# Layer 2's x of tiles 0 to 13 transposed by VectorE in 32x32 blocks, after a trip through DRAM

## The edit

Tile pairs 0 to 6 of the next layer's x are stored to DRAM, loaded back with each 32-row quadrant of columns on its own partitions into `resid` (free in layer 1), and transposed in 32x32 blocks by VectorE into `yT`. Pair 7 is still transposed by TensorE. Columns of x go to partitions as 2p + k in place of 128k + p, in both layers, and the weights are loaded to match. VectorE's loop over steps 6 to 13 of layer 1 is written out.

```diff
-    w_dram = W.rearrange("l (k p) c -> l p k c", p=P)
+    w_dram = W.rearrange("l (p k) c -> l p k c", k=K)
+    x_next = nc.dram_tensor("x_next", [N, D], F32, kind="Internal").ap()
+    x_next_dram = x_next.rearrange("(u t p) c -> u p t c", t=2, p=P)
+    x_next_quads = x_next.rearrange("(u n r) (q c) -> u q r n c", u=U, r=BLK, q=A)
+    BY_PE = [list(range(U)), list(range(U - 1, U))]
...
+        def xT_part(l, u):
+            if u in BY_PE[l]:
+                return by_k(tp[:, u % 2, :]).rearrange("p k (t i) -> p k t i", t=2)
+            return yT[:, 2 * u:2 * u + 2, :, :].rearrange("p t k i -> p k t i")
+        x_quads = resid[:, :, :].rearrange("p t c -> p (t c)")
...  (SyncE)
+            def store_x(pair):
+                sp.wait_ge(x_next_ready, 2 * pair + 2)
+                sp.dma_start(x_next_dram[pair], x_next_pairs[:, pair, :, :]).then_inc(x_next_stored, 16)
+
+            def load_x_quads(pair):
+                sp.wait_ge(x_next_stored, 16 * pair + 16)
+                if not (isinstance(pair, int) and pair == 0):
+                    sp.wait_ge(x_blocks_ready, 2 * pair)
+                for q in range(A):
+                    sp.dma_start(x_quads[q * BLK:(q + 1) * BLK, :].rearrange("r (n c) -> r n c", c=2 * BLK),
+                                 x_next_quads[pair, q]).then_inc(x_quads_moved, 16)
...
                     for b in range(2):
                         move_quadrants(l, 2 * u + b, b)
+                        if not last:
+                            (load_x_quads if b else store_x)(u - 2)
                         load_adj(2 * u + b + 2, b)
...
+                        if s == T - 1:
+                            load_x_quads(U - 3)
+                        store_x(U - 3 if s == T - 2 else U - 2)
                         load_adj(s + 2 - T, s % 2)
+                if not last:
+                    load_x_quads(U - 2)
...  (ScalarE)
             def keys_round(l, u):
-                act.wait_ge(xT_ready, l * U + u + 1)
-                nc.scalar.copy(keys_hi[:, :, pair_cols(u)], by_k(tp[:, u % 2, :])).then_inc(keys_hi_ready, 1)
+                if u in BY_PE[l]:
+                    act.wait_ge(xT_ready, xT_count(l, u))
+                else:
+                    act.wait_ge(x_blocks_ready, x_blocks(l, u))
+                if l > 0 and u == 0:
+                    act.wait_ge(scores_ready, C * l * T)
+                nc.scalar.copy(keys_part(keys_hi, u), xT_part(l, u)).then_inc(keys_hi_ready, 1)
...
-                    for u in range(2, 6):
-                        keys_round(l + 1, u)
+                    keys_round(l + 1, 2)
+                    keys_round(l + 1, 3)
                     step(l, T + 1, 1, split_next=False, scoring=False)
                     store_y(l + 1, 0)
+                    keys_round(l + 1, 4)
+                    keys_round(l + 1, 5)
                     store_y(l + 1, 1)
+                    keys_round(l + 1, 6)
                     scale_pv_lo(l, T - 1, 1)
-                    keys_round(l + 1, 6)
...  (VectorE)
+            def transpose_x(quads, tiles, e):
+                nc.vector.transpose(
+                    tiles[:, :, e, :].rearrange("p t (a r) -> p t a r", a=A),
+                    quads.rearrange("p (t a r e) -> p e t a r", a=A, r=BLK, e=K)[:, e, :, :, :]
+                ).then_inc(x_blocks_ready, 1)
...  (in a step, ahead of the mask)
+                if pair is not None:
+                    await_x_quads(pair)
+                    for e in range(K):
+                        transpose_x(x_quads, yT_pairs[:, pair, :, :, :], e)
...
-                with dve.Fori(3 if last else 2, T // 2 - 1) as u:
-                    for b in range(2):
-                        step(l, 2 * u + b, b)
+                    for t in range(6, T - 2):
+                        step(l, t, t % 2, pair=t // 2 - 3 if t % 2 else None)
...  (after the last step of layer 1: pair 4 among the maxima of tile 15, pairs 5 and 6 as here)
-                    for u in range(2, 6):
-                        keys_rest(l + 1, u)
+                    keys_rest(l + 1, 2)
+                    keys_rest(l + 1, 3)
                     step(l, T + 1, 1, scoring=False)
                     store_y(l + 1, 0)
+                    keys_rest(l + 1, 4)
+                    await_x_quads(U - 3)
+                    for e in range(K):
+                        transpose_x(x_quads, yT_pairs[:, U - 3, :, :, :], e)
+                    keys_rest(l + 1, 5)
                     store_y(l + 1, 1)
+                    await_x_quads(U - 2)
+                    for e in range(K):
+                        transpose_x(x_quads, yT_pairs[:, U - 2, :, :, :], e)
                     keys_rest(l + 1, 6)
...  (TensorE)
-                    transpose_x(l + 1, 0)
-                    transpose_x(l + 1, 1)
                     weigh(l, T - 3, 1)
-                    transpose_x(l + 1, 2)
-                    transpose_x(l + 1, 3)
                     weigh(l, T - 2, 0)
-                    transpose_x(l + 1, 4)
-                    transpose_x(l + 1, 5)
                     queries(l + 1, 0)
                     queries(l + 1, 1)
                     weigh(l, T - 1, 1)
-                    transpose_x(l + 1, 6)
                     queries(l + 1, 2)
```

More of the change, by code:

```diff
@@ L113, in gat_resnorm_kernel @@
         xT_ready = sem("xT_ready")
+        x_next_stored = sem("x_next_stored")
+        x_quads_moved = sem("x_quads_moved")
+        x_blocks_ready = sem("x_blocks_ready")
         keys_hi_ready = sem("keys_hi_ready")
@@ L162, in wT_raw, with by_mk, xT_count, x_blocks @@
             return pv[:, h, :] if l == 0 else moved[:, 1, 2 + h, :]
+        yT_pairs = yT[:, :, :, :].rearrange("p (u t) k i -> p u t k i", t=2)
+        x_next_pairs = x_all[:, L - 1, :, :].rearrange("p (u t) c -> p u t c", t=2)
+        def by_mk(l, raw):
+            return raw.rearrange("p (m k n) -> p m k n" if l == 0 else "p (m n k) -> p m k n", m=K, k=K)
         m_halves = [scores[:, 0:2, 0:D], tp[:, 0, :].rearrange("p (k i) -> p k i", k=K)]
+        def xT_count(l, u):
+            return sum(len(BY_PE[i]) for i in range(l)) + BY_PE[l].index(u) + 1
+        def x_blocks(l, u):
+            return K * (u + 1)
+        def xT_part(l, u):
+            if u in BY_PE[l]:
+                return by_k(tp[:, u % 2, :]).rearrange("p k (t i) -> p k t i", t=2)
+            return yT[:, 2 * u:2 * u + 2, :, :].rearrange("p t k i -> p k t i")
+        def keys_part(keys, u):
+            return keys[:, :, pair_cols(u)].rearrange("p k (t i) -> p k t i", t=2)
         def y_bank(n, f):
@@ L247, in _ @@
                     load_adj(s + 2, s % 2)
-                with sp.Fori(2, T // 2 - 1) as u:
+                if not last:
+                    for s in range(4, 6):
+                        move_quadrants(l, s, s % 2)
+                        store_x(0) if s % 2 == 0 else load_x_quads(0)
+                        load_adj(s + 2, s % 2)
+                with sp.Fori(2 if last else 3, T // 2 - 1) as u:
                     for b in range(2):
                         move_quadrants(l, 2 * u + b, b)
+                        if not last:
+                            (load_x_quads if b else store_x)(u - 2)
                         load_adj(2 * u + b + 2, b)
@@ L387, in wT_round @@
                 hi, _ = wT(l, h)
-                nc.scalar.copy(hi, by_k(wT_raw(l, h))).then_inc(wT_hi_ready, 1)
+                nc.scalar.copy(hi.rearrange("p m (k n) -> p m k n", k=K),
+                               by_mk(l, wT_raw(l, h))).then_inc(wT_hi_ready, 1)
             def m_round(l):
@@ L572, in wT_rest, with await_x_quads @@
                 dve.wait_ge(wT_hi_ready, 2 * l + h + 1)
-                hi, lo = wT(l, h)
-                nc.vector.tensor_tensor(lo, by_k(wT_raw(l, h)), hi.bitcast(F32),
+                hi, lo = (a.rearrange("p m (k n) -> p m k n", k=K) for a in wT(l, h))
+                nc.vector.tensor_tensor(lo, by_mk(l, wT_raw(l, h)), hi.bitcast(F32),
                                         ALU.subtract).then_inc(wT_split, 1)
+            def await_x_quads(pair):
+                dve.wait_ge(x_quads_moved, 16 * A * pair + 16 * A)
+            def transpose_x(quads, tiles, e):
[3 more added lines that the diff above has]
+                ).then_inc(x_blocks_ready, 1)
             def m_rest(l):
@@ L583, in keys_rest @@
                 dve.wait_ge(keys_hi_ready, l * U + u + 1)
-                nc.vector.tensor_tensor(keys_lo[:, :, pair_cols(u)], by_k(tp[:, u % 2, :]),
-                                        keys_hi[:, :, pair_cols(u)].bitcast(F32),
-                                        ALU.subtract).then_inc(keys_split, 1)
+                nc.vector.tensor_tensor(keys_part(keys_lo, u), xT_part(l, u),
+                                        keys_part(keys_hi, u).bitcast(F32), ALU.subtract).then_inc(keys_split, 1)
             def wh_rest(l, v):
@@ L706, in last_tile, with step @@
                                         ALU.add).then_inc(resid_ready, 1)
```

(25 more changed lines are left out.)

## The computation

```python
def _gat_layer(x, W, adj):                 # x (2048, 256), W (256, 512), adj (2048, 2048), all float32
    Wh, Ws = jnp.split(x @ W, 2, axis=-1)
    a = jax.nn.softmax(Wh @ Ws.T, axis=-1) * adj
    return jax.nn.leaky_relu(a @ Wh + x, 0.01)

def reference(x, adj, W_stack):            # W_stack (2, 256, 512)
    y = x
    for l in range(2):
        y = _gat_layer(y, W_stack[l], adj)
    return _layernorm(x + y, axis=-1)
```

## The kernel as it stood

| | us |
|---|---|
| time, median of 3 runs | 425.04 (424.74 to 425.29) |
| the profiled execution, own time / its span | 424.78 / 422.8 |
| TensorE matmuls busy | 414.6 (98%) |
| VectorE busy | 334.9 (79%) |
| GpSimd busy | 236.7 (56%) |
| ScalarE busy | 213.3 (50%) |
| chain that ended last | TensorE 93% |

### Profiler output for the unedited kernel

How to read it: one execution, slowest core, us unless ns; L and a number is a source line. 1 busy time by engine, 2 the same in 40 slices (tenths; PEclk the granted TensorE clock), 3 DMA queues, 4 the chain that set the end, 5 groups by cost and what they waited for, 6 DMA issues and landing times.

```text
span 422.8 us, 8234 instructions
## 1 busy us (share of the span) xinstructions
PE 414.6 (98%) x2217; PEld 358.9 (85%) x2217; DVE 334.9 (79%) x629; ACT 213.3 (50%) x507; POOL 236.7 (56%) x273
## 2 busy tenths in 40 slices
PE   7999999999999999999999999999999999999994
PEld 6988988888888888888989888888888888888894
DVE  3667998887888888888655688989898989899865
ACT  3533655555454545456443355654646465555550
POOL 2110175656565656665551016876868777777772
PEclk9999999999999999999999999999999999999999
DMA  7802866666666666665420267766766666667401
GB/s 247 240 36 71 214 197 206 188 204 188 198 191 199 191 197 189 191 194 170 116 84 0 50 197 222 206 188 195 222 206 210 198 209 194 208 182 214 137 12 37
DMA packets 37814, 71.86 MB, mean 170 GB/s; under 512 B 12960, under 2 KB 17824, under 8 KB 33696
## 3 DMA queue, kind: packets, MB, share of 16 engines
q1 hardware_dynamic: 31840, 63.47, 50.2%
q10 hardware_dynamic: 5952, 8.13, 7.5%
HBM read 36.96 MB, written 2.10 MB: 92 GB/s over the span
## 4 chain that ended last, share of the span: by engine, by line
PE 93%; POOL 2%; issue 1%; DMA 1%; DVE 1%; SPq 0%; POOLq 0%; DVEq 0%
PE pv L980 26%; PE scores L946 14%; PE scores L947 14%; PE scores L948 14%; PE pv L992 13%; PE scores L925 2%; PE scores L923 2%; PE scores L924 2%; PE tp L887 2%; PE pv L905 2%; PE pv L906 2%; PE pv L907 2%; DMA x_all<-in_x_dram 1%; POOL probsT_lo L295 1%; DVE probsT_lo L652 0%
## 5 line engine op out<-in xcount | busy, mean ns | idle before, releaser
L295 POOL TENSOR_TENSOR probsT_lo<-probsT,probsT_hi 128x512 fp32r<-128x512 f32 x124 | 160.9, 1324 | 7.2 <-PE pv L992 4.1
L459 ACT ACTIVATE scores<-scores,neg_max 128x512 f32<-128x512 f32 x128 | 84.5, 660 | 98.4 <-DVE neg_max L609 98.4
L980 PE MATMUL pv<-wh,probsT_hi 128*128 128x512 f32 x496 | 117.8, 390 | 0.0
L980 PEld LDWEIGHTS pv<-wh,probsT_hi 128*128 128x128 f32 x496 | 92.9, 188 | 19.2
L626 DVE TENSOR_TENSOR probs<-scores,adj_sb 128x512 f32<-128x512 f32 x128 | 82.4, 685 | 25.7 <-ACT scores L459 25.5
L287 POOL TENSOR_TENSOR yT_lo<-yT,yT_hi 128x256 fp32r<-128x256 f32 x32 | 24.3, 758 | 138.6 <-ACT yT_hi L421 138.6
L604 DVE TENSOR_REDUCE bank_max<-scores 128x1 f32<-128x512 f32 x128 | 87.0, 686 | 18.4 <-PE scores L948 17.2
L946 PE MATMUL scores<-keys_hi,yT_hi 128*128 128x512 f32 x256 | 100.0, 391 | 0.0
L947 PE MATMUL scores<-keys_lo,yT_hi 128*128 128x512 f32 x256 | 99.9, 390 | 0.0
L948 PE MATMUL scores<-keys_hi,yT_lo 128*128 128x512 f32 x256 | 99.6, 389 | 0.0
L643 DVE STREAM_TRANSPOSE probsT<-moved 128x512 f32<-128x512 f32 x124 | 77.0, 678 | 0.1
(11 more groups left out here) (91 smaller groups left out, 359.8 us busy)
## 6 DMA issues: line engine op xcount, KB each, us to landing
adj_sb<-in_adj_dram SPq DMA_DIRECT2D x32, 1024.0 KB, 5.3
moved<-probs SPq DMA_DIRECT2D x372, 64.0 KB, 2.0
moved<-probs ACTq DMA_DIRECT2D x124, 64.0 KB, 2.7
out_dram<-normed SPq DMA_DIRECT2D x16, 128.0 KB, 4.9
x_all<-in_x_dram SPq DMA_DIRECT2D x2, 512.0 KB, 6.2
x_all<-in_x_dram SPq DMA_DIRECT2D x1, 1024.0 KB, 9.5
moved<-in_L_gnn_W_stack_dram SPq DMA_DIRECT2D x3, 256.0 KB, 3.0
moved<-in_L_gnn_W_stack_dram SPq DMA_DIRECT2D x4, 128.0 KB, 8.8
```

Of the source, the lines that this page charges most:

```text
L295: nc.gpsimd.tensor_tensor(probsT_lo[:, j, :], probsT[:, j, :], probsT_hi[:, j, :].bitcast(F32), ALU.subtract).then_inc(probsT_split, 1)
L459: nc.scalar.activation(scores[:, c, :], scores[:, c, :], ACT.Exp, bias=neg_max[:, b:b + 1], accum_out=bank_sum[:, b, c:c + 1]).then_inc(ex ...
L980: mm = nc.tensor.matmul(pv[:, b, :], hi, wh[:, m, :], start=m == 0, stop=False)
```

## A guess before measuring

The prediction took TensorE to bound the kernel, also between the layers. From 425.04 us it took 3.05 us for the removed transposes and added 0.3 us for a wait: 422.3 us, range 421.4 to 424.2.

## Measured

Change in run time: +0.38%.

| | before | after |
|---|---|---|
| time, median (lowest to highest), 12 runs each | 425.00 (424.26 to 425.29) | 426.32 (425.24 to 428.52) |
| ratio, 95% interval | | 1.0038 (1.0027 to 1.0049) |
| the profiled execution, own time / span | 424.78 / 422.8 | 425.97 / 424.1 |
| TensorE / VectorE busy | 414.6 / 334.9 | 413.4 / 341.1 |

The account below looks back on a forecast made before the run.

Parts of the forecast that it names:

- Seven pairs taken off TensorE are worth 3.05 us: Between the layers: transposes of x's pairs 0 to 6 leave TensorE's chain, two pairs 0.87 us, one 0.44, saving 3.05 us.
- The first four pairs vanish on VectorE, and the transfers beside them: Layer 1: block transposes, 0.7 us a pair, fit VectorE's waits before masks; 0.5 MB transfers join queues about 0.6 busy.
- 0.3 us for GpSimd's last split of tile 14: At the junction: the second weigh wants the split near 206.7 us, GpSimd ends it at 207.08; 0.3 us charged.
- The other inputs come in time: At the junction: last weigh wants transposed probabilities about 2.3 us earlier, VectorE gives them about as much earlier; no charge.
- The way to slower was a slow load of pair 6: Near 215 us: pair 6's load taking 8.8 us, not about 3, delays the remaining transpose about 5 us; kernel 427 us.
- The new order of columns costs nothing: Columns of x on partitions, both layers: the prediction has no term for their new order.

## Looking back

### Why the prediction missed: the gain was real, and two costs took more than all of it

I forecast 422.3 us, 2.7 us faster; the kernel took 426.32 us, 1.3 us slower than 425.00, and outside the range.

The main cause is a new wait in the junction between the layers. TensorE keeps one transpose there, of pair 7, which needs tile 15's x. The change put the work for pair 6 ahead of that tile's on ScalarE and VectorE, and pair 6's load may only begin when pair 5 has been transposed out of the same buffer. TensorE stood 1.78 us ahead of the kept transposes, and its place against the kernel before went from 1.13 us ahead to 0.87 us behind. With two smaller waits this ate the whole gain: from the first weigh of layer 1 to the first weigh of layer 2 the traces take 202.11 us before and 202.10 us after. With only tile 15's instructions put ahead of pair 6's, that stretch took 201.13 us and the kernel 424.11 us; with only a second buffer for pair 6, and the order kept, 200.20 us and 424.36 us. By their ratios to the kernel before, the two repairs take off 1.5 and 1.7 us. Each brings the change back to the time of the kernel before (1.0003, interval 0.9979 to 1.0028, and 0.9997, 0.9981 to 1.0012), not clearly below it.

The second cause is the order of columns. Put alone into the kernel before, it took 425.94 against 424.66 us in the same session: 1.3 us slower. With x read at a stride of two, the weight load of a transpose takes 209 ns in place of 140, and eight transposes 0.95 us in the chain in place of 0.87; that gives 0.4 us in the junction and about as much at the start. The first two issues of the weights' loads take 1.34 us in place of 0.96, and so x's are issued 0.4 us later; how late x then lands varies from run to run. In the changed kernel's profiled execution the first weigh started 1.04 us late. With layer 1's columns alone put back it started on time, but the kernel was no faster (427.12 us): the wait in the junction took the gain again. With both repaired, tile 15 first and layer 1's columns as before, the kernel took 423.40 us, 0.9964 of before.

Step by step:

- *Seven pairs taken off TensorE are worth 3.05 us.* Right in size. With tile 15 first, a second buffer, and layer 1's columns as before, the kernel took 422.54 us against 424.92 in the same session, 2.4 us less, near what I had forecast for the change as it stood.
- *The first four pairs vanish on VectorE, and the transfers beside them.* Right: 0.84 us a pair where I estimated 0.7, and from the first weigh of layer 1 to its twelfth repeat 132.08 us in both kernels, though the moves of probabilities take 2.5 us in place of 2.0.
- *0.3 us for GpSimd's last split of tile 14, which TensorE's weigh of that tile now wants earlier.* Right in kind, too small: the queries behind that weigh got back 0.64 us less than was removed, of which the trace shows 0.33 us as idle of the matmuls and 0.5 us as a wait of the weight loads. The best version keeps this wait (0.4 us).
- *The other inputs come in time, since VectorE gives the last tile's transposed probabilities as much earlier as TensorE wants them (about 2.3 us).* This is the step that failed. I put the wait for the other inputs at nothing; it was 1.78 us for tile 15's x, and 0.3 us for the rest of pair 5. The last weigh itself found its probabilities without a wait in the profile, but what stands behind them on VectorE, pairs 5 and 6 and tile 15's x, came late. The chain of these probabilities begins at the last score of tile 15, which is ahead of all removed transposes: maximum, exponentials and mask, then twelve quadrant moves issued by SyncE in 7.5 us, then the transposes. From tile 15's last maximum to the start of the transposes it took 15.13 us before and 14.64 us after, so it gained 0.5 us and not 2.3. The transposes started at 211.73 us against 211.18 before, after 2.30 us of waiting for the moves, though VectorE had nothing else to do. Before, work on keys had filled that time and hidden that the moves land about half a microsecond before it ends (an estimate: the last issue near 208.6 us and the 2.05 us that the move takes after the change). Everything behind shifted: pair 5 was transposed by 218.4 us and not by 215.
- *The way to slower was a slow load of pair 6.* The right place and the wrong reason. I let the case happen only if the load took 8.8 us; it took 3.8 us from first issue to landing, close to the usual case of 3 that I had written. It began 3.5 us later than I had placed it, of which 1.0 us is the later start of that execution, and that was enough. That the time came near the 427 us of that case is luck.
- *The new order of columns costs nothing.* It stood in the diff and in none of my terms; it was worth 1.3 us.

The wider scatter is not explained. The wait can add to it: the load of pair 6 took 2.47 us after its last issue in the changed kernel and 3.48 us with layer 1's columns put back, where the DMA engines were 0.04 busy in its last full microsecond (221 to 222 us), and behind the longer wait the clock fell. But it is not the whole cause. With the second buffer, whose trace has no wait for x, ten runs still spread over 3.2 us, and with tile 15 first eight runs over 4.1 us; with the order of columns alone six spread over 1.4 us, and with all three edits four lay within 0.4 us. Nor does the clock order the times: among the changed kernel's twelve executions the three with a mean granted clock of 0.991 or 0.992 took 426.9 to 427.7 us and those at 0.998 and above 425.2 to 426.8 us, but the two at 0.995 took 425.8 and 428.5 us, and with tile 15 first the slowest execution, 427.1 us, had 0.998.

On the chain through the moves: the Trainium skill, in Perfetto Trace Analysis, DMA Optimizations, says that where the time goes into generating descriptors, spreading the DMAs over several issuing engines may help. The trace agrees with the condition in that SyncE is busy issuing, twelve times 0.6 us, until 7.5 us after the first mask; what fills an issue it does not show, and whether spreading them helps here was not tried.

### What to carry to other kernels

When work is taken off the engine that bounds a stage, ask of each input of what remains where its chain begins: a chain that starts ahead of the removed work gains little (0.5 us of 2.3 here), and becomes the next limit. Where one buffer and a fixed order serve a row of transfers, put what the bounding engine wants next ahead of the wait for the last transfer, and price the transfer by when it can start, not only by how long it takes. Price the layout that a change brings along as a change of its own; here it cost 1.3 us by itself, where the best version won 2.4 us. And compare two traces from a common point on: the profiled execution with tile 15 first was 2.3 us faster than the changed kernel's, and 1.3 us of that lay ahead of the first weigh, which this order does not touch.

### What the runs showed of the hardware

A weight load of a 128x128 float32 block read at a stride of two elements took 209 ns against 140 ns contiguous, and a group of four such transposes 0.49 us against 0.44. The matmuls themselves hardly changed (283 against 273 ns).

With layer 1's columns put back, TensorE had nothing to do for 2.82 us, until 226.13 us. Its granted clock was 0.79 in 226 to 228 us, 0.50 (1.2 GHz) in 228 to 230 us and 0.86 in 230 to 232 us; after 1.78 us, in the changed kernel, it stayed at 1.00 throughout. From the first weigh of layer 1 to the third last of layer 2 the first execution took 347.70 us and the other 345.18; of these 2.5 us the longer wait is 1.0. The Trainium skill, in TensorE: Matmul & The Clock Gate, HAM oscillation — how this bites in real kernels, tells of the same course: a wait for a DMA throttles the array, and the work that follows starts at the low clock. The first of the two traces agrees that the clock falls with such a wait, but not on when: it was still at 1.00 in 226.4 to 227 us, after the work had begun again, and at 0.50 from 227.5 us on.
